# New step orders, an unbroken run of filler at the start, ten staging places, and two chunks in plain float32, in a two-block sequence layer

## What was changed

- `STAGING_PLACES` 7 to 10, with 8 of them (5 before) in a tile of their own; the ring of hidden activations `h` 3 to 4 buffers; a smaller scratch for dynamic DMA.
- Chunks 0 and 1 (the first two of the first half of SSM) are computed with one plain float32 product for each of the three, straight from the staging places, from `first_x` and `first_h`, which lie in room of the keys and queries. Their weights are still split, whole and not in two parts, for chunks 8 and 9 of the second half. The first two token tiles are modulated once into `first_x`; their high and low parts are made from it.
- All step lists are new. TensorE's begins with 20 `warm` steps in one piece (8 before), with `turn:0` after `quarter:0`; it has 47 `warm` steps in all (35 before).
- The gates are stored with one transfer for each of the two, not four, and spread from rows of another layout.

The diff, cut to its core:

```diff
-STAGING = 5
+STAGING = 8
 CHUNKS = 64
-H_RING = 3
+H_RING = 4
 SCORE_PARTS = 2
 XHATS = 2
-SPLIT = 2
+PLAIN = 2
...
-EARLY_UNITS, STAGING_PLACES = 40, 7
+EARLY_UNITS, STAGING_PLACES = 40, 10
...
-warm:0 warm:1 warm:2 warm:3 warm:4 warm:5 warm:6 warm:7 turn:0@0 quarter:0 warm:8 warm:9 warm:10 warm:11 quarter_turn:0 warm:12 warm:13 quarter:1
-warm:14 warm:15 warm:16 warm:17 quarter_turn:1 quarter:2 turn:1@1 warm:18 warm:19 quarter_turn:2 warm:20 quarter:3 warm:21 warm:22 warm:23 warm:24
-warm:25 warm:26 quarter_turn:3 m1_block:0@2 m1_block:1 m1_block:2 warm:27 warm:28 warm:29 warm:30 m1_block:3 m1_start:0 m1_start:1@3 m1:0 m1:1 m1:2@0
-warm:31 warm:32 warm:33 warm:34 m2_start:0 m1:3@1 m2:0 m2_start:1 m2:1 m2_start:2 m2:2 m2_start:3 m2:3 m1:4@2 m1:5@3 m1:6@0 turn:2@1 m2_start:4 m2:4
-m1:7@2 turn:3@3 m2_start:5 ada:8@0 m2:5 m2_start:6 m2:6 m2_start:7 gate:0@1 gate:1 m2:7 ada:9 ada:10 ada:11 m1_start:8@2 m1:8 m1:9@3 m2_start:8 m2:8
...
+warm:0 warm:1 warm:2 warm:3 warm:4 warm:5 warm:6 warm:7 warm:8 warm:9 warm:10 warm:11 warm:12 warm:13 warm:14 warm:15 warm:16 warm:17 warm:18 warm:19
+quarter:0 warm:20 warm:21 warm:22 warm:23 quarter_turn:0 quarter:1 turn:0@3 warm:24 warm:25 warm:26 warm:27 warm:28 warm:29 warm:30 quarter_turn:1
+quarter:2 warm:31 warm:32 turn:1@1 warm:33 warm:34 quarter_turn:2 quarter:3 warm:35 warm:36 warm:37 warm:38 warm:39 warm:40 warm:41 warm:42
+quarter_turn:3 m1_block:0@2 m1_block:1 m1_block:2 m1_block:3 m1:1@1 warm:43 warm:44 warm:45 warm:46 m2_start:0 m2:0 m2_start:1 m2:1 m1_start:2@0 m1:2
+m1:3@1 m2_start:2 m1:4@2 m2:2 m2_start:3 m2:3 m1:5@0 m2_start:4 m2:4 turn:2@3 m1:6@2 m2_start:5 m2:5 turn:3@1 m2_start:6 m2:6 m1:7@0 m1_start:8@2 m1:8
+m2_start:7 gate:0@1 m2:7 gate:1 m1:9@0 m2_start:8 m2:8 m1:10@2 m1:11@1 m1:12@0 m2_start:9 m2:9 ada:8@3 m2_start:10 m2:10 m1:13@2 m1:14@0 ada:9 m1:15@2
...
-load_silu:0 silu:0 load_gelu:0 normalise:0 first_hi:0 first_mod:0 normalise:1 first_hi:1 first_mod:1 first_hi:2 first_mod:2 hi_a:0 hi_b:0 hi_a:1
-hi_b:1 first_hi:3 first_mod:3 hi:2 hi:3 gelu:0 gelu:1 gelu:2 hi:4 hi:5 gelu:3 hi:6 hi:7 normalise:2 gelu:4 gelu:5 normalise:3 gelu:6 x_hi:2 gelu:7
...
+load_silu:0 silu:0 normalise:0 first_mod:0 normalise:1 first_mod:1 first_mod:2 hi:0 first_mod:3 hi:1 gelu:0 first_hi:0 gelu:1 hi:2 first_hi:1 hi:3
+hi:4 gelu:2 hi:5 gelu:3 gelu:4 normalise:2 hi:6 gelu:5 normalise:3 hi:7 gelu:6 gelu:7 gelu:8 hi:8 gelu:9 gelu:10 hi:9 gelu:11 gelu:12 hi:10 gelu:13
...
 DVE_STEPS = """
-cond:0 bq:0 stats:0 quarter_rows:0 stats:1 quarter_table:0 quarter_rows:1 quarter_table:1 quarter_rows:2 first_hi:0 first_hi:1 quarter_table:2
-first_mod:0 first_hi:2 first_mod:1 first_mod:2 quarter_rows:3 first_lo:0 quarter_table:3 first_hi:3 first_mod:3 first_lo:1 first_lo:2 lo:2 lo_b:1
-stats:2 stats:3 split_h:0 split_h:1 split_h:2 mask:0 lo:5 split_h:3 lo:6 split_h:4 split_h:5 modulate:2 split_h:6 x_lo:2 modulate:3 split_h:7 x_lo:3
...
+stats:0 quarter_rows:0 stats:1 quarter_table:0 quarter_rows:1 quarter_table:1 quarter_rows:2 quarter_table:2 first_mod:0 quarter_rows:3 first_mod:1
+first_mod:2 quarter_table:3 first_mod:3 lo:1 first_lo:0 first_lo:1 lo:2 lo:3 stats:2 lo:4 split_h:2 split_h:3 lo:5 stats:3 split_h:4 lo:6 split_h:5
+modulate:2 x_hi:2 split_h:6 x_lo:2 modulate:3 x_hi:3 x_lo:3 split_h:7 split_h:8 gates:0 split_h:9 split_h:10 lo:8 split_h:11 mask:0 split_h:12
...
 SP_STEPS = """
-consts:0 x:0 unit:0 x:1 unit:1 unit:2 unit:3 unit:4 unit:5 unit:6 unit:7 x:2 x:3 unit:8 unit:9 late:0 unit:10 unit:11 unit:12 b2:0 unit:13 unit:14
...
+consts:0 x:0 unit:0 x:1 unit:1 unit:2 unit:3 unit:4 unit:5 unit:6 unit:7 unit:8 x:2 unit:9 x:3 unit:10 unit:11 unit:12 unit:13 b2:0 unit:14 unit:15
...
+        first_x, first_h = kq[:, 0, 0, :, :], kq[:, 0, 1, :, :]
...
+            if step == "turn" and n < HALF_TILES:
+                return (first_mod_act, first_mod_dve)[n], KC
+            if step == "m1" and n < PLAIN:
+                return hhi_done, n + 1
+            return {"turn": (xn_ready, n + 1), "m1": (h_ready, n - PLAIN + 1), "ada": (rows_copied, n // KC - 1), "gate": (gates_copied, n // 2 + 1), "ada_turn": (table_ready, n - 1),
...
+                    kind, n = STREAM[UNIT_BEFORE[q]]
+                    if kind == "w" and n < PLAIN:
+                        sp.wait_ge(m2_done, n + 1)
...
             def store_gates(item):
 
                 sp.wait_ge(gates_copied, item + 1)
-                for part in range(GROUPS):
-                    sp.dma_start(gates_dram[item][:, part * P:(part + 1) * P],
-                                 gates[part * COND_COLS:part * COND_COLS + BPC, item, :]).then_inc(gates_stored[item], 16)
+                sp.dma_start(gates_dram[item], gates[:, item, :]).then_inc(gates_stored[item], 16)
 
             def spread_gates(item):
-                sp.wait_ge(gates_stored[item], 16 * GROUPS)
-                sp.dma_start(gate_rows[item].rearrange("p t d -> p (t d)"),
-                             gates_dram[item].rearrange("(a t) d -> a (t d)", a=1).to_broadcast([P, BPC * D])).then_inc(gate_loaded[item], 16)
+                sp.wait_ge(gates_stored[item], 16)
+                sp.dma_start(gate_rows[item], gates_dram[item].rearrange("(a g c) k -> a g (c k)", a=1, c=COND_COLS)[:, :, 0:BPC * P]
+                             .to_broadcast([P, GROUPS, BPC * P])).then_inc(gate_loaded[item], 16)
...
             def first_block(k):
 
                 target = take_bank("m1", 0) if k == 0 else bank("m1", 0)
-                pe.wait_ge(first_hi_act, k + 1)
-                pe.wait_ge(first_hi_dve, k + 1)
+                pe.wait_ge(first_mod_act, k + 1)
+                pe.wait_ge(first_mod_dve, k + 1)
                 if k == 0:
-                    pe.wait_ge(*rounded(0, 0))
-                products(target[:, 0:HTOK], [(slot(0, HI)[:, k * P:(k + 1) * P], tokens(0, HI, k))], first=k == 0)
+                    pe.wait_ge(*loaded(STREAM_AT["w", 0]))
+                last = nc.tensor.matmul(target[:, 0:HTOK], staged(STREAM_AT["w", 0])[:, k * P:(k + 1) * P], first_x[:, k, :],
+                                        start=k == 0, stop=k == KC - 1)
+                if k == KC - 1:
+                    last.then_inc(m1_done, 1)
+
+            def plain_product(g):
+
+                target = take_bank("m1", g)
+                pe.wait_ge(*loaded(STREAM_AT["w", g]))
+                products(target[:, 0:HTOK], [(staged(STREAM_AT["w", g])[:, k * P:(k + 1) * P], first_x[:, k, :]) for k in range(KC)],
+                         first=True, last=True).then_inc(m1_done, 1)
+
+            def plain_second(g, tile):
+                return nc.tensor.matmul(wide[:, tile, :], first_h[:, g, tile * P:(tile + 1) * P], staged(STREAM_AT["w", g])[:, D:2 * D],
+                                        start=g == 0, stop=False)
...
+                if g < PLAIN:
+                    return plain_product(g)
...
             def second_start(g):
                 stage, half, c, i = chunk(g)
                 pe.wait_ge(hhi_done, g + 1)
-                if half == 0 and i < SPLIT:
-                    pe.wait_ge(*rounded(i, 1))
-                    pe.wait_ge(*split_done(i, 1))
+                if g < PLAIN:
+                    plain_second(g, 0)
+                    return
                 if is_first_chunk(g) and stage == FF:
 
                     pe.wait_ge(x_final, HALF_TILES * (half + 1))
@@ -579,7 +601,10 @@
 
             def second_rest(g):
 
-                pe.wait_ge(h_ready, g + 1)
+                if g < PLAIN:
+                    plain_second(g, 1).then_inc(m2_done, 1)
+                    return
+                pe.wait_ge(h_ready, g - PLAIN + 1)
...
-            def first_high(k):
+            def first_high(n):
+
+                blocks = (slice(0, KC - 1), slice(KC - 1, KC))[n]
+                act.wait_ge(first_mod_act, blocks.stop)
+                act.wait_ge(first_mod_dve, blocks.stop)
+                nc.scalar.activation(xn[:, 0, HI, blocks, :], first_x[:, blocks, :], ACT.Copy).then_inc(first_high_done, 1)
+
+            def first_modulate(k):
 
                 act.wait_ge(x_turned, 1)
                 act.wait_ge(quarter_table, k + 1)
-                nc.scalar.activation(x_part(0, HI)[:, k, :], bank("turn", 0)[:, k * P:(k + 1) * P], ACT.Identity,
-                                     bias=tables[:, SSM, 0, k, 0:1], scale=tables[:, SSM, 1, k, 0:1]).then_inc(first_hi_act, 1)
-
-            def first_modulate(k):
-
-                act.wait_ge(quarter_table, k + 1)
-                part = bank("turn", 0)[:, k * P:(k + 1) * P]
-                nc.scalar.activation(part, part, ACT.Identity, bias=tables[:, SSM, 0, k, 0:1],
+                nc.scalar.activation(first_x[:, k, 0:P], bank("turn", 0)[:, k * P:(k + 1) * P], ACT.Identity, bias=tables[:, SSM, 0, k, 0:1],
                                      scale=tables[:, SSM, 1, k, 0:1]).then_inc(first_mod_act, 1)
...
                 act.wait_ge(m1_done, g + 1)
-                if g >= H_RING:
+                if g >= H_RING + PLAIN:
 
```

(109 more changed lines are left out.)

70 lines of the change are left out of this document (26 added, 44 removed).

## The program it belongs to

```python
# block 0: a gated two-branch MLP under adaptive norm, then a gated feed-forward
emb = silu(t) @ ada_w + ada_b
shift, scale, gate_msa = split(emb, 3)
norm = layernorm(x) * (1 + scale) + shift
norm = where(mask, norm, 0)
fwd = gelu(norm @ ssm_w1 + ssm_b1) @ ssm_w2 + ssm_b2          # 512 -> 512 -> 512
bwd = gelu(norm @ bwd_w1 + bwd_b1) @ bwd_w2 + bwd_b2
x = x + gate_msa * where(mask, fwd + bwd, 0)
shift_mlp, scale_mlp, gate_mlp = split(silu(t) @ ffada_w + ffada_b, 3)
ff = layernorm(x) * (1 + scale_mlp) + shift_mlp
x = x + gate_mlp * (gelu_tanh(ff @ ff_w1 + ff_b1) @ ff_w2 + ff_b2)   # 512 -> 1024 -> 512
# block 1: attention of 16 heads of 32 and an MLP of 2048, each under adaptive norm
xn = (layernorm(x) * ln1_w + ln1_b) * (1 + scale_a) + shift_a        # from t @ wt_attn + bt_attn
q, k, v = xn @ wq + bq, xn @ wk + bk, xn @ wv + bv
x = x + softmax(q k^T / sqrt(32)) v @ wo + bo
xn = (layernorm(x) * ln2_w + ln2_b) * (1 + scale_f) + shift_f        # from t @ wt_ffn + bt_ffn
x = x + gelu(xn @ w1 + b1) @ w2 + b2                                 # 512 -> 2048 -> 512
```

## The kernel as it stood

| | before |
|---|---|
| median of 3 runs | 293.79 us (293.36 to 295.27) |
| profiled execution | 293.93 us |
| span of its slowest core | 292.3 us (cores 287.8 to 292.3) |
| TensorE busy | 278.6 us, 95% |
| ScalarE busy | 161.3 us, 55% |
| VectorE, GpSimd busy | 127.7 us, 128.3 us, 44% each |
| DMA | 37.91 MB, mean 130 GB/s |
| the chain that ended last | PE 91%, DVE 3%, issue 2%, DMA 2% |

### One profiled run, no edit

One profiled execution on the slowest core, in us unless ns is written; L12 is line 12 of the kernel. 1 busy time (PEld: TensorE's weight loads), 2 busy tenths in 40 slices (PEclk: granted clock), 3 DMA queues, 4 the chain that ended last, 5 costly groups with the idle time before them and its releaser, 6 DMA issues.

```text
span 292.3 us, 6342 instructions; the slowest of 8 cores (287.8 to 292.3 us)
## 1 busy us (share of the span) xinstructions
PE 278.6 (95%) x2073; PEld 241.9 (83%) x2073; DVE 127.7 (44%) x300; ACT 161.3 (55%) x392; POOL 128.3 (44%) x99
## 2 busy tenths in 40 slices
PE   2699999999999999999999999799999999999994
PEld 2469897798777979979999978698879999889983
DVE  1258934355538556178164355663551111211212
ACT  4247755346852635595698979695643274423240
POOL 0208660446835304499748684962260367200000
PEclk9999999999999999999999999999999999999999
DMA  6997593499999205047402240220040200000102
GB/s 159 327 322 234 186 327 137 146 281 313 350 352 323 117 9 210 0 156 252 169 2 61 85 130 18 74 72 3 2 145 3 72 0 2 0 0 3 72 2 72
DMA packets 11040, 37.91 MB, mean 130 GB/s; under 512 B 1248, under 2 KB 1792, under 8 KB 10752
## 3 DMA queue, kind: packets, MB, share of 16 engines
q1 hardware_dynamic: 11008, 37.50, 38.9%
HBM read 36.43 MB, written 1.06 MB: 128 GB/s over the span
## 4 chain that ended last, share of the span: by engine, by line
PE 91%; DVE 3%; issue 2%; DMA 2%; ACT 1%; DVEq 0%; POOL 0%; SPq 0%; ACTq 0%; POOLq 0%
PE banks L448 46%; PE wide L561 30%; PE banks L461 3%; PE banks L523 2%; PE wide L645 2%; PE wide L467 2%; DMA x_tiles<-x_dram 2%; PE banks L656 1%; PE wide L478 1%; PE wide L637 1%; DVE weights L828 1%; PE wide L489 1%; PE banks L510 1%; DVE bn L794 1%; ACT xhat L715 1%
## 5 line engine op out<-in xcount | busy, mean ns | idle before, releaser
L448 PE MATMUL banks<-xn,weights 128*128 128x256 f32 x960 | 123.3, 286 | 0.3 <-issue 0.2
L448 PEld LDWEIGHTS banks<-xn,weights 128*128 128x128 f32 x960 | 119.3, 192 | 4.6 <-issue 3.2
L1019 POOL TENSOR_TENSOR weights<-staging,weights 128x1024 fp32r<-128x1024 f32 (+1 forms) x33 | 76.5, 2337 | 56.1 <-ACT weights L708 48.7
L561 PE MATMUL wide<-weights,h 128*128 128x512 f32 x384 | 94.6, 395 | 0.4 <-DVE h L823 0.4
L561 PEld LDWEIGHTS wide<-weights,h 128*128 128x128 f32 x384 | 69.9, 188 | 16.1 <-issue 2.8
L741 ACT ACTIVATE h<-banks,consts 128x256 fp32r<-128x256 f32 x64 | 30.3, 473 | 69.5 <-PE banks L448 41.1
L823 DVE TENSOR_TENSOR h<-banks,h 128x256 fp32r<-128x256 f32 x64 | 26.7, 422 | 78.5 <-ACT banks L742 78.4
L708 ACT ACTIVATE weights<-staging 128x1024 fp32r<-128x1024 f32 x34 | 35.6, 1071 | 9.5 <-PE wide L561 5.9
L742 ACT ACTIVATE banks<-banks,consts 128x256 f32<-128x256 f32 x64 | 28.3, 442 | 0.0
L1039 POOL TENSOR_TENSOR probs<-probs,inv 128x512 f32<-128x512 f32 x16 | 16.5, 1040 | 16.0 <-DVE inv L983 16.0
L761 ACT ACTIVATE probs<-wide,negmax 128x128 f32<-128x128 f32 x64 | 22.4, 413 | 0.2 <-DVE negmax L973 0.2
(11 more groups left out here) (83 smaller groups left out, 235.4 us busy)
## 6 DMA issues: line engine op xcount, KB each, us to landing
staging<-stream_dram SPq DMA_DIRECT2D x50, 512.0 KB, 7.3
values<-stream_dram SPq DMA_DIRECT2D x10, 512.0 KB, 8.1
x_tiles<-x_dram SPq DMA_DIRECT2D x4, 256.0 KB, 6.9
probs<-gate_rows SPq DMA_DIRECT2D x1, 1024.0 KB, 7.6
probsT<-gate_rows SPq DMA_DIRECT2D x1, 1024.0 KB, 13.2
bias_rows<-rows_att_dram SPq DMA_DIRECT2D x1, 768.0 KB, 11.2
out_dram<-x_tiles SPq DMA_DIRECT2D x3, 256.0 KB, 2.1
bias_rows<-rows_ssm_dram SPq DMA_DIRECT2D x1, 512.0 KB, 6.5
```

Of the source, the lines that this page charges most:

```text
L448: done = nc.tensor.matmul(target, lhs, rhs, start=first and s == 0, stop=last and s == len(steps) - 1)
L561: return nc.tensor.matmul(wide[:, HALF_TILES * half + tile, :], h[:, g % H_RING, a, tile * P:(tile + 1) * P], slot(i, b)[:, D:2 * D], star ...
L1019: nc.gpsimd.tensor_tensor(slot(i, LO)[:, columns], staged(STREAM_AT["w", i])[:, columns], f32(slot(i, HI)[:, columns]), ALU.subtract).then ...
```

## A guess before measuring

From 32.66 us on TensorE was taken to bound the kernel. 293.8 - 4 (rate) - 1 (quarter 0 first) + 2 (plain products) - 2 (no split waits) - 0.5 (middle) = 288.3 us; prediction 288.5 us, range 285 to 294.

## Timing with the edit

Run time went up by 3.6%.

The changed kernel took 304.85 us, median of 4 runs (303.88 to 305.52), against 293.76 us (4 runs) before: 1.0365 times the time, 95% interval 1.0318 to 1.0412. The change made the kernel slower by about 11 us. The slowest core spans 303.6 us, not 292.3 us.

The account below looks back on a forecast made before the run.

Parts of the forecast that it names:

- The rival for a slower kernel: TensorE's rate stays low until 25 us despite the filler; about 297 us; chance of slower by over 1% 0.12.
- The start: Before 32.66 us: higher rate -4 us, earlier quarter 0 -1, no split waits -2, plain products +2.
- The filler's term: Startup steps and two turns, about 9 us at the low rate, cost some 4 to 5 us less; 4 in the sum.
- the order, the splits, the plain products and the places together: Quarter 0 ahead of turn 0 1 us less, no split waits 2 less, plain products 2 more, staging places 0.5 less.
- The plain products: Chunks 0 and 1: four products 1.9 us against 1.43 split, second ones 1.9 against 1.38; about 2 us more.
- The middle: Behind the start: ten staging places keep the transfers ahead, 0.5 us less.

## Looking back

### Why the prediction was wrong

**The step that failed.** The change stores each of the two sets of gate rows as 128 rows of 512 bytes and spreads them to all partitions by reading 2 KB pieces that lie 16 KB apart. The prediction's sum had no term for these transfers, and it took TensorE to bound the kernel from 32.66 us on, with little idle time. In the changed kernel TensorE stood for 11.1 us in one wait behind the first of these spreads.

**The main cause.** With the gate edit alone in the kernel before, the time was 304.98 us, 1.0377 times before: the whole loss. With it alone taken back out of the changed kernel, the time was 287.9 us. The first spread of 1 MB took 19 to 20 us to land on every core of the changed kernel, where it took 7.3 to 8.5 us before. VectorE needs the rows to finish the first stage, and its order puts splits that TensorE waits for behind it. On the slowest core TensorE stood for 11.1 us, then ran at a granted clock of 0.50 until about 79 us (3.1 us more for the products there), and waited 3.2 us more behind the second spread: 17.4 us. The part of the kernel from chunk 4 on took 269.3 us there; with the gate rows put back it took 252.9 us, 16.4 us less, a wait of 0.7 us for the spread still in it.

**Why the transfer was slow.** The same bytes, in the same pieces of 2 KB, took 18.0 to 19.8 us with the groups 16 KB apart and 7.4 to 13.3 us with them 18.5 KB apart, all else in the kernel equal (310.1 and 295.4 us, one run each). The store in one transfer is not to blame: with four, at 16 KB, the spread was as slow. Rows of 2 KB that lie 2.5 KB apart took 9.2 to 12.8 us, whole pieces of 8 KB 8.2 to 9.8 us. So the distance is the larger part and the size of the pieces the smaller one. That the equal distances fall on the same part of the memory is a likely reading; no run here shows it.

The Trainium skill, DMA: Bandwidth & Descriptors, in Latency and other measured facts, tells of copies that ran at 207 GB/s with a row pitch of 512 KB and at 103 GB/s with one of 4 or 8 MB, and advises to pad the pitch by a few KB. These runs show a loss of that kind already at a distance of 16 KB, where all partitions read the same pieces: 2.5 KB more brought the landing from 18.0 to 19.8 us down to 7.4 to 13.3 us.

**The rival for a slower kernel was another one.** It was that TensorE would stay at the low rate for 25 us, at 297 us. That did not happen. With the gate rows put back, the first quarter product behind the fillers took 0.64 us on five of the eight cores, not 1.08, and the second one on all eight, at 10.4 to 11.4 us.

**The start came out as forecast in its sum, not in its terms.** The sum had 5 us for it: 4 for the higher rate, 1 for asking for quarter 0 first, 2 for no longer waiting for the splits of chunks 0 and 1, less 2 for their plain products. Measured: chunks 0 to 3 and the first product of chunk 4 are done 4.6 us earlier (34.3 against 38.9 us), and 5.3 us earlier (33.6 us) with the gate rows put back. The filler's term was too low: with eight fillers at the head, not twenty, and the gate rows put back, the kernel took 293.5 us (nine runs), not 287.9 (two runs, on another chip; the kernel before differs by 0.5 us between the two), so it is worth about 5.6 us by itself. Those 293.5 us are the time of the kernel before (0.999 times), so the order, the splits, the plain products and the places together come to about nothing, where the sum had 1.5 us. That the two misses cancel is luck. A part of the filler's miss can be named: the 4 us counted quarter products, picks and turns. The 23 fillers between them (`warm:20` to `warm:42`) gain from the rate too: they took 6.1 us at the low rate and 3.5 us at the full one.

**Why the filler is worth so much on 8 cores.** Second quarter product of core 1 and last one of core 2, in one execution of the kernel before (start us, us):

```profile
11.66 0.64 PE L478 MATMUL wide<-staging,silu 128*32 128x256 f32 x8
...
20.14 1.08 PE L478 MATMUL wide<-staging,silu 128*32 128x256 f32 x8
```

Core 1 spanned 287.8 us, core 2 292.3 us. Six of the eight cores ran all four quarter products in 1.08 us. The metric is the slowest core. With twenty fillers and the gate rows put back, all eight were at the full rate by their second quarter product and spanned 284.5 to 286.4 us. It is no guarantee: in the changed kernel the slowest core fell back to a granted clock of 0.50 at about 11 us, in or just behind a wait of 1.37 us. The Trainium skill, TensorE: Matmul & The Clock Gate, in What's actually happening, says that the chip watches the activity in windows that run free of the kernel's start, so that the moment of the change differs from run to run; the cores of one run here differ likewise (before its second quarter product on core 1, after 20 us on core 2).

**The plain products were priced right.** Four first products took 1.89 us (forecast 1.9) and the second products of a chunk 3.67 / 2 = 1.83 us (1.9), against 1.43 and 1.38 us split: 1.8 us more for two chunks. The Trainium skill, FP8 and Floating Point Precision, in TensorE Precision Notes, says that true float32 makes 4 passes; by this case's rows a plain product of 256 columns takes 0.47 us and a split one's float32r product 0.12 us, which agrees.

**The middle was nearly right.** 0.5 us was forecast for the ten places and the later orders. It came to 0.5 us on the slowest cores (253.4 to 252.9 us) and to about 1 us on the others. The forecast sum of 288.3 us fits the kernel without its gate edit, 287.9 us; it missed the kernel as it was changed by 16.6 us.

### What to carry to other kernels

Price every transfer that a diff touches, small and far from its headline too. Here one store and one broadcast of 1 MB had about 9 us between issue and use (53.8 and 62.9 us), of which the landing before took 7.6 us. Made slower, they undid some 6 us of gain and took 11 us more. When a broadcast reads pieces from DRAM, pack them into one contiguous row: four short stores that pack the rows were far cheaper than one that left them spaced. Where they can't be packed, try another distance; 18.5 KB was far better than 16 KB, and no third one was tried for such groups. On several cores, look at the fast cores of the run before: if some already show a rate or a span that others don't, what brings all of them there is worth about the difference to the slowest (5.6 us between the fastest and the slowest core with eight fillers, 5.6 us gained by twenty).
